# Row loads six tiles ahead, and a last attention batch without queries, keys and values of a ninth one

## The diff under test

The lags of ScalarE's stream in `experts` grow by four, so that `load(s)` runs four tiles earlier against the two copies. The last batch of `middle` leaves out `q0`, `kv` and `vt` and what belongs to them on all engines; SyncE's loop over batches runs seven times, and its eighth turn stands by itself. `routing` no longer copies batch 0 into a ninth place.

```diff
 # routing, SyncE
-            for halves_of in (xnt_hi, xnt_lo):
-                sp.dma_start(halves_of[B], halves_of[0]).then_inc(copied, 16)
...
-            sp.wait_ge(copied, 32)
 # middle, SyncE
-            with sp.Fori(0, B) as b:
+            def turn(b, last):
                 stack(b, 1, b)
...
-                sp.wait_ge(u_done, at(b, NU, U_AT["q3"] + 1))
-                load_tokens(b + 1, 0)
+                if not last:
+                    sp.wait_ge(u_done, at(b, NU, U_AT["q3"] + 1))
+                    load_tokens(b + 1, 0)
                 stack(b, 3, b)
-                sp.wait_ge(u_done, at(b, NU, U_AT["up15"] + 1))
-                load_tokens(b + 1, 1)
-                stack(b + 1, 0, b)
+                if not last:
+                    sp.wait_ge(u_done, at(b, NU, U_AT["up15"] + 1))
+                    load_tokens(b + 1, 1)
+                    stack(b + 1, 0, b)
+            with sp.Fori(0, B - 1) as b:
+                turn(b, False)
+            turn(B - 1, True)
 # middle, ScalarE
-                copy_out(b, "q0")
-                copy_out(b, "kv")
-                high(b, "q0")
-                high(b, "kv")
+                if b < B - 1:
+                    copy_out(b, "q0")
+                    copy_out(b, "kv")
+                    high(b, "q0")
+                    high(b, "kv")
 # middle, VectorE: rotate and low_part of q0 and kv, place_values, likewise
 # middle, TensorE
-                queries(b, 0)
-                project(b, "kv", wkv_hi, wkv_lo)
+                if b < B - 1:
+                    queries(b, 0)
+                    project(b, "kv", wkv_hi, wkv_lo)
                 pe.wait_ge(o_out, at(b, KC, KC))
                 attention_result(b, 0)
                 attention_result(b, 1)
-                turn_values(b)
+                if b < B - 1:
+                    turn_values(b)
 # experts, ScalarE
-            in_a_row(((2, turned_x), (4, turned_h), (0, load)), SLOT_TILES)
+            in_a_row(((6, turned_x), (8, turned_h), (0, load)), SLOT_TILES)
```

More of the change, by code:

```diff
@@ L353, in routing @@
         weighed, tagged_saved, named = sem("r_weighed"), sem("r_tagged_saved"), sem("r_named")
-        expert_made, expert_saved, copied = sem("r_expert_made"), sem("r_expert_saved"), sem("r_copied")
+        expert_made, expert_saved = sem("r_expert_made"), sem("r_expert_saved")
         block = ctx.enter_context(nc.Block())
@@ L711, in _ @@
                 stack(b, 2, b)
-                sp.wait_ge(u_done, at(b, NU, U_AT["q3"] + 1))
-                load_tokens(b + 1, 0)
+                if not last:
+                    sp.wait_ge(u_done, at(b, NU, U_AT["q3"] + 1))
+                    load_tokens(b + 1, 0)
                 stack(b, 3, b)
-                sp.wait_ge(u_done, at(b, NU, U_AT["up15"] + 1))
-                load_tokens(b + 1, 1)
-                stack(b + 1, 0, b)
-            for landed, value in (*((a, stacked(B, 0)) for a in qs_in[0]), (xh_in, 32 * B), (xlo_in, 32 * B)):
+                if not last:
[5 more added lines that the diff above has]
+            turn(B - 1, True)
+            for landed, value in (*((a, stacked(B - 1, 2 + u)) for u in range(2) for a in qs_in[u]),
+                                  (xh_in, 32 * (B - 1)), (xlo_in, 32 * (B - 1))):
                 sp.wait_ge(landed, value)
@@ L979, in batch @@
                         add_bias(b, s - 5)
[L980 to L983, removed]
+                if b < B - 1:
+                    rotate(b, "q0")
+                    low_part(b, "q0")
+                    rotate(b, "kv")
+                    low_part(b, "kv")
                 add_result(b, 4)
                 add_result(b, 5)
-                place_values(b)
+                if b < B - 1:
+                    place_values(b)
             def add_bias(b, i):
@@ L1511, in build @@
 def build(nc, x, w_fc1_gate, gate_bias, wq, wkv, wproj, bproj, wup, wdown, w1, w2, wfc2, consts, out):
-    xnt_hi = nc.dram_tensor("xnt_hi", (B + 1, P, KC, S), F32, kind="Internal").ap()
-    xnt_lo = nc.dram_tensor("xnt_lo", (B + 1, P, KC, S), F32, kind="Internal").ap()
+    xnt_hi = nc.dram_tensor("xnt_hi", (B, P, KC, S), F32, kind="Internal").ap()
+    xnt_lo = nc.dram_tensor("xnt_lo", (B, P, KC, S), F32, kind="Internal").ap()
     rows = nc.dram_tensor("rows", (T, ROW), F32, kind="Internal").ap()
```

## What the kernel has to compute

```python
xn = layernorm(x)                                   # x: (8, 512, 512)
# attention
q = rotary(xn @ w_q.T);  k, v = split(xn @ w_kv.T)  # k rotary too
attn = softmax(causal(q @ k.T)) @ v
attn = attn @ w_proj.T + b_proj
# experts: every token goes to 8 of 32
cw = chosen_and_normalised(sigmoid(xn @ gate_w.T))  # (4096, 32), 8 nonzero per row
x_lat = xn @ fc1_w.T                                # (4096, 256)
h = relu(x_lat @ w1[e].T) ** 2 * cw[:, e]           # for the tokens of expert e
y_lat = sum_e h @ w2[e].T
out = x + attn + (y_lat @ fc2_w.T) + relu2(xn @ up.T) @ down.T
```

## The kernel as it stood

| | |
|---|---|
| median of 3 runs | 1928.56 us (1921.91 to 1930.13) |
| profiled execution: its own time / span | 1933.36 us / 1931.8 us |
| TensorE busy | 1717.5 us, 89% of the span |
| VectorE / ScalarE / GpSimd busy | 62% / 47% / 43% |
| mean granted TensorE clock | 0.966 |
| expert tiles: first row turned at | 1165.68 us |

### One profiled run, no edit

One profiled execution on the slowest core, in us unless ns is written; L12 is line 12 of the kernel. 1 busy time (PEld: TensorE's weight loads), 2 busy tenths in 40 slices (PEclk: granted clock), 3 DMA queues, 4 the chain that ended last, 5 costly groups with the idle time before them and its releaser, 6 DMA issues. The chain is left out here.

```text
span 1931.8 us, 38241 instructions
## 1 busy us (share of the span) xinstructions
PE 1717.5 (89%) x10144; PEld 1369.2 (71%) x10144; DVE 1200.5 (62%) x3644; ACT 901.4 (47%) x2474; POOL 838.7 (43%) x719
## 2 busy tenths in 40 slices
PE   5801899999999999999999997989999998999978
PEld 5801786777867778676786766777777777778766
DVE  7786776867767677676776853444444444444447
ACT  2320674756747577475774742333333333333321
POOL 0052342433424334243343413666666665666640
PEclk9955999999999999999999998999999999999989
DMA  7983333433334333343333427777777777787759
GB/s 286 355 332 48 97 123 111 138 115 108 118 117 138 115 105 120 119 136 116 104 120 121 135 86 164 136 138 134 148 139 134 139 150 162 142 160 121 118 155 355
DMA packets 191280, 282.85 MB, mean 146 GB/s; under 512 B 34408, under 2 KB 132975, under 8 KB 187860
## 3 DMA queue, kind: packets, MB, share of 16 engines
q0 software_dynamic: 60528, 92.74, 23.4%
q1 hardware_dynamic: 75476, 122.17, 20.9%
q10 hardware_dynamic: 55088, 65.67, 11.3%
HBM read 128.27 MB, written 134.14 MB: 136 GB/s over the span
## 5 line engine op out<-in xcount | busy, mean ns | idle before, releaser
L1395 POOL DMA_INDIRECT sums<-e_y,e_where x288 | 447.6, 1554 | 284.2 <-DVE e_y L1350 125.2
L752 POOL DMA_INDIRECT slot_rows<-m_row,m_idx x256 | 266.7, 1042 | 520.4 <-ACT m_sc L804 435.7
L804 ACT ACTIVATE m_sc<-m_sc,m_low 128x512 f32<-128x512 f32 (+3 forms) x512 | 283.8, 556 | 147.7 <-DVE m_low L933 146.6
L1425 PE MATMUL e_psH<-e_w,e_xt 128*128 x1152 | 301.0, 384 | 0.1
L1425 PE MATMUL e_psY<-e_w,e_ht 128*128 x1152 | 297.4, 381 | 0.0
L933 DVE CUSTOM_DVE_ANT_0 m_sc<-m_psS,cst 128x512 f32<-128x512 f32 (+3 forms) x512 | 229.6, 485 | 105.2 <-PE m_psS L1085 105.1
L1296 ACT ACTIVATE e_xt<-e_psX 128x256 f32<-128x256 f32 x288 | 110.3, 383 | 280.3 <-PE e_psX L1414 251.2
L1335 DVE TENSOR_SCALAR e_relu<-e_psH 128x256 f32<-128x256 f32 x288 | 122.2, 424 | 189.9 <-PE e_psH L1425 179.6
L1425 PEld LDWEIGHTS e_psH<-e_w,e_xt 128*128 128x128 f32 x1152 | 198.3, 192 | 15.6 <-issue 0.5
L1425 PEld LDWEIGHTS e_psY<-e_w,e_ht 128*128 128x128 f32 x1152 | 197.4, 192 | 15.0 <-issue 0.2
L1301 ACT ACTIVATE e_ht<-e_psT 128x256 f32<-128x256 f32 x288 | 110.3, 383 | 206.6 <-PE e_psT L1439 206.6
(11 more groups left out here) (192 smaller groups left out, 3195.3 us busy)
## 6 DMA issues: line engine op xcount, KB each, us to landing
e_row<-slot_rows ACTq DMA_DIRECT2D x288, 144.5 KB, 2.6
m_qs<-m_qhi SPq DMA_DIRECT2D x264, 64.0 KB, 2.0
e_w<-in_w SPq DMA_DIRECT2D x64, 256.0 KB, 3.6
m_qs<-m_qlo SPq DMA_DIRECT2D x132, 64.0 KB, 2.0
f_xt<-in_x SPq DMA_DIRECT2D x8, 1024.0 KB, 9.1
xnt_hi<-f_hi SPq DMA_DIRECT2D x8, 1024.0 KB, 4.2
xnt_lo<-f_lo SPq DMA_DIRECT2D x8, 1024.0 KB, 7.2
sums<-empty POOLq DMA_DIRECT2D x32, 256.0 KB, 2.5
```

The lines of the kernel that those rows point to most:

```text
L752: pool.indirect_dma_start(out=xs, out_offset=bass.IndirectOffsetOnAxis(ap=idx[u][:, k:k + 1], axis=0), in_=row[u][:, :], in_offset=None).t ...
L804: nc.scalar.activation(cols, cols, ACT.Exp, bias=low[:, h % 2, i:i + 1], scale=-1.0, accum_out=total[:, h % 2, i:i + 1]).then_inc(exp_done, 1)
L1395: pool.indirect_dma_start(out=both_sums, out_offset=bass.IndirectOffsetOnAxis(ap=where[u % NY][:, 0:1], axis=0), in_=y[u % NY][:, :], in_o ...
L1425: mm = pe.matmul(out[u % 2][:, 0:INTER], lhs[u % 2][:, c * P:(c + 1) * P], w[:, bass.ds(e * W + c * INTER, INTER)], start=(c == 0), stop=( ...
```

## Expected

The prediction took TensorE, idling for late row loads, to bound the expert tiles. From 1928.6 us it took 55 (65 less 10 for scatters) and 6 for the last batch: 1868 us, range 1856 to 1891.

## Measured

Faster: a run takes 3.4% less time than it did.

| | before | after |
|---|---|---|
| median | 1929.68 us (8 runs, 1921.91 to 1933.03) | 1864.32 us (8 runs, 1862.53 to 1867.20) |
| ratio, 95% interval | | 0.9664, 0.9649 to 0.9679 |
| profiled execution: own time / span | 1933.36 / 1931.8 us | 1865.62 / 1864.1 us |
| first row turned to last scatter issued | 1165.68 to 1862.71, 697.0 us | 1160.62 to 1795.12, 634.5 us |

The change takes 65.4 us off, 3.4%. The two traces differ by 67.7 us in span, and the last scatter of the expert stage is issued 67.6 us earlier: all of the gain lies ahead of it, and 62.5 us of it within the expert tiles.

What follows compares the result with a forecast made beforehand.

Steps and rivals of the forecast that it cites:

- TensorE bounds the expert tiles and late rows are all of its excess: Expert tiles: 268 tiles take 640 us, 2.39 each against 2.16 undisturbed; 61 us excess, about 65 us over all 288 tiles.
- scatters would take 10 us back: Expert tiles, GpSimd: weight bursts delay scatter landings once tiles are closer; two spare result buffers absorb most, 10 us taken off.
- the margin has to exceed any landing: Row loads, asked 2.8 us before the turn: four tiles earlier adds about 8.7 us of margin, more than any wait seen.
- What makes the rows late: Expert tiles: any landing delay reaches TensorE; weight bursts were named only as delaying landings after the change, within the 10 us.
- the last batch's extra work is worth 6 us: Last attention batch: without a nonexistent batch's queries and keys/values, output products start at about 1139, not 1144.7; 6 us.
- the copy dropped from the routing counts as nothing: Routing: the dropped copy of batch 0 was counted as nothing.
- The sum: Whole kernel: 1928.6 less 55 for the expert tiles and 6 for the last batch, 1868 us.

## Afterwards

### Why the prediction was right, and where its sizes were off

The main cause is the row loads' margin. Before, a tile's row was asked for 2.8 us before TensorE had to turn it, and the loads took 2.0 to 5.3 us to land (median 2.6). TensorE, the limit of the stage, stood still for every late one and never got that time back: 2.39 us a tile against 2.16 when nothing waited. Asked for four tiles earlier, the rows land as slowly as before (2.0 to 5.5 us), and TensorE is busy for 400.00 of 400 us in the middle of the stage. With the longer lags alone, and the last batch as it was, the kernel took 1869.84 us beside 1930.12, 60.3 us less, where the whole change takes off 65.4.

- **That TensorE bounds the expert tiles and late rows are all of its excess: right.** The forecast took 640 us less 268 tiles at 2.16 us, scaled to 65 us for 288 tiles. From the first row turned to the last scatter the stage lost 62.5 us, and a tile now takes 2.164 us. The forecast gave TensorE's weight load waiting 71.4 us for rows as the cause; that is not the loss itself, and neither are the 42.5 us that the matmuls behind it waited. The count of tiles, 61 us, was the right measure.
- **That scatters would take 10 us back: wrong, between 1200 and 1780 us it was nothing.** This term was mis-sized. The scatters do land late, 7.0 us after their issue at the longest in 1350 to 1750 us before (5.4 with the weights out of the way), and GpSimd waits for them as long as before (101.5 us in 580, after 94.0 in 640), but TensorE has no idle time there, and the whole stage lost 62.5 of the 65 us. The forecast spoke of two spare result buffers; there are six for three scatters in flight, so three are spare. With only three buffers the kernel took 1874.90 us, 10.6 us more: the size was about that of the cost without spare buffers, not of the kernel's. GpSimd also catches up: after a delay its scatters start 1.86 us apart (1.55 busy and 0.30 between), against TensorE's 2.17 a tile.
- **That the margin has to exceed any landing: right, and 8.7 us more was generous.** Rows three tiles ahead instead of six, 5.0 us from load to turn, took 1867.75 us; 6.5 us of row waits were left of some 70, and the 3.4 us to the whole change lie within the scatter of the runs.
- **What makes the rows late: left open by the forecast.** It named the bursts of weight loads for the scatters only. With all weights loaded at the start of the stage, and the old lags, a tile took 2.235 us later on, between 2.41 before and 2.162 after, so that roughly seven tenths of the lateness are theirs and that of the early loads of partial results, which were moved with them. In the kernel before, over 80 us, the four slowest of six late rows went out 1.3 to 1.5 us after a weight load. The Trainium skill, on its page "DMA: Bandwidth & Descriptors", section "Issuing engines are not separate DMA queues", states that transfers from all issuing engines run on the same 16 DMA engines and interleave. The traces agree: with SyncE's weight loads moved out of 1350 to 1750 us, the waits for the rows that ScalarE asks for fell from 74.4 to 27.1 us there.
- **That the last batch's extra work is worth 6 us: right.** From the last values' copy to the next stage's first row load it takes 24.8 us in the three kernels with that work and 18.7 in the four without, 6.1 us less whatever the lags, and the whole change is 5.5 us faster than the lags alone. Left out alone, with rows still late, it measured 3.3 us with an interval of -0.6 to 7.1: consistent, and no proof by itself.
- **That the copy dropped from the routing counts as nothing: not contradicted.** The last attention batch ended no earlier than before (1.0 us later in the trace; 1138.2 to 1138.6 us in three traces with the copy, 1137.1 to 1139.8 in four without); it was not run by itself.
- **The sum.** 1868 us was forecast and 1864.32 measured. The terms by the traces are 62.5 and 6.1 us where 55 and 6 stood, less 1.0 us by which the attention ended later: 67.6. The medians differ by 65.4, because the trace before is of a run 3.7 us above its median, and part of the nearness of the total is owed to that. With the run-to-run spread of the kernel before (11 us) a closer account isn't to be had from medians.

### What to carry to other kernels

When an engine is nearly always busy, look at what ends its few idle times: a busy share of 93% here hid a transfer that was asked for 2.8 us ahead and landed after 2.0 to 5.3. The 29 us of idle time in 400 even understate it: 166 tiles at 2.164 us make 359 us, so that 41 were lost. Compare the time from issue to use with the longest landing, not with the median, which fitted here; one more tile of distance gave nearly everything, and buffers were already there for it (16 rows, of which only two were asked for ahead). The Trainium skill has this as a rule, on its page "DMA: Bandwidth & Descriptors", section "Rules for kernel authors": issue the DMA early and wait on its semaphore late. What the traces add is how early: 2.8 us was too little here, 5.0 nearly enough.

### What the runs showed that was not expected

Late rows seem to make a kernel's time uncertain as well: the two kernels with the old lags spread over 11 to 17 us from run to run (1926.3 to 1937.67 in 13 runs of the kernel before, 1920.48 to 1937.23 in 10 of the one without the extra batch), the changed one over 4.7 us in 8 runs. Rows three tiles ahead, with hardly a wait left, still spread over 9.5 us in 4 runs, so this is not shown; why was not tried. And late transfers did not need the weight loads: with all weights in, rows of 144.5 KB among the scatters still took up to 4.7 us to land, and GpSimd's scatters and the row loads kept the DMA engines at a share of 0.73.
